# Attention over two kinds of keys: the wait for a sequence's values moves from its first scores to its first value products

## The diff under test

A second semaphore per buffer, val_in, takes the completions of the values' loads. It is an earlier stage's semaphore used on: tile_in has been counted to 32 for each of 4 groups by then, and val_in counts on from there, 16 for each load. seq_in now counts keys and queries alone, 32 per sequence. The first scores of a sequence wait for seq_in, the first value products for val_in. The order in which the loads are issued is as before.

```diff
         seq_in, mask_in = ([sig(f"{n}{p}") for p in range(2)] for n in ("seq_in", "mask_in"))
+        val_in = [tile_in[n].later(32 * GROUPS, 16) for n in range(2)]
...
             def load_values(s):
                 p = s % 2
-                sp.dma_start(val_sb[p][0:KT_W, 0:3, :], v_mid[s]).then_inc(seq_in[p].sem, 16)
+                sp.dma_start(val_sb[p][0:KT_W, 0:3, :], v_mid[s]).then_inc(val_in[p].sem, 16)
...
                 s, m = divmod(M, CT)
                 if m == 0:
-                    pe.wait_ge(seq_in[s % 2].sem, 48 * (s // 2) + 48)
+                    pe.wait_ge(seq_in[s % 2].sem, 32 * (s // 2) + 32)
                     pe.wait_ge(lat_keys.sem, s + 1)
...
                 s, m = divmod(M, CT)
                 if m == 0:
                     pe.wait_ge(v_set.sem, s + 1)
+                    pe.wait_ge(val_in[s % 2].sem, val_in[s % 2].at(s // 2))
                 pe.wait_ge(pT_act.sem, 2 * M + 2)
```

## What the kernel has to compute

```python
h = jnp.concatenate([x, latents], axis=1)            # 361 context rows + 100 latents
q = (latents @ q_w + q_b).reshape(b, k_len, NH, DH)
kv = (h @ kv_w + kv_b).reshape(b, p + k_len, NH, DH, 2)
kmat, v = (kv[..., 0], kv[..., 1])
attn = jnp.einsum('bkhd,bnhd->bhkn', q, kmat) / DH   # scores
attn = jnp.where(full_mask[:, None, None, :], attn, -jnp.inf)
attn = jax.nn.softmax(attn.astype(jnp.float32), axis=-1)
attn_out = jnp.einsum('bhkn,bnhd->bkhd', attn, v)    # value products
attn_out = attn_out.reshape(b, k_len, H) @ out_w + out_b + residual
```

## The kernel as it stood

| | |
|---|---|
| time, median of three runs (lowest, highest) | 1856.88 us (1851.34, 1861.51) |
| the profiled execution's own time | 1851.87 us |
| its span | 1850.0 us |
| TensorE matmul (PE) busy | 1665.4 us, 90% of the span |
| VectorE (DVE) busy | 1040.6 us, 56% |
| ScalarE (ACT) busy | 710.4 us, 38% |
| GpSimd (POOL) busy | 520.7 us, 28% |
| scores, line 1041: busy, mean, idle before | 69.6 us, 613 ns, 40.4 us |
| one load of values, of keys | 744.0 KB, 728.0 KB |
| share of DMA val_sb<-v_mid in the chain that ended last | 10% |

### Profiler output for the unedited kernel

How to read it: one execution, slowest core, us unless ns; L and a number is a source line. 1 busy time by engine, 2 the same in 40 slices (tenths; PEclk the granted TensorE clock), 3 DMA queues, 4 the chain that set the end, 5 groups by cost and what they waited for, 6 DMA issues and landing times.

```text
span 1850.0 us, 26815 instructions
## 1 busy us (share of the span) xinstructions
PE 1665.4 (90%) x10608; PEld 1298.8 (70%) x10608; DVE 1040.6 (56%) x1788; ACT 710.4 (38%) x1487; POOL 520.7 (28%) x262
## 2 busy tenths in 40 slices
PE   4799999599999999989898877898998879999998
PEld 2678879366666666567787774666665558888998
DVE  3535624577788788757546534666777734322221
ACT  2343342322222233224324335677877723211211
POOL 0513404577877777700000011010100001111121
PEclk7698897699999999989998888999999979999999
DMA  4021122724334333321211214434334340102010
GB/s 162 18 90 47 69 80 79 253 88 139 110 115 140 111 117 113 98 92 53 90 53 36 97 52 134 111 92 110 96 110 116 133 172 1 72 1 71 0 36 18
DMA packets 115042, 165.27 MB, mean 89 GB/s; under 512 B 25072, under 2 KB 95344, under 8 KB 114928
## 3 DMA queue, kind: packets, MB, share of 16 engines
q1 hardware_dynamic: 113120, 162.07, 27.6%
q10 hardware_dynamic: 1808, 1.62, 0.3%
HBM read 106.78 MB, written 56.89 MB: 88 GB/s over the span
## 4 chain that ended last, share of the span: by engine, by line
PE 69%; DMA 12%; issue 8%; DVE 6%; POOL 3%; ACT 2%; SPq 0%; DVEq 0%; POOLq 0%; ACTq 0%
PE ps_all L728 17%; PE ps_all L729 15%; PE ps_all L730 15%; DMA val_sb<-v_mid 10%; PE ps_all L1126 2%; PE ps_all L828 2%; PE ps_all L816 2%; PE ps_all L1052 2%; PE ps_all L1041 2%; PE ps_all L1067 2%; POOL mixed_raw L1556 1%; PE ps_all L817 1%; DVE ring L1739 1%; DMA res_in<-x_mid 1%; DMA v_mid<-v_out 1%
## 5 line engine op out<-in xcount | busy, mean ns | idle before, releaser
L1607 POOL TENSOR_TENSOR ring<-ring,rec_in 128x1600 f32<-128x1600 f32 x64 | 232.7, 3636 | 105.5 <-DVE ring L1739 105.5
L1739 DVE TENSOR_TENSOR_SCAN ring<-rec_in,ps_all 128x400 f32<-128x400 f32 x256 | 238.7, 974 | 8.5
L1888 DVE CUSTOM_DVE_ANT_0 masked_s<-ps_all,mask_r 100x472 f32<-100x472 f32 x256 | 155.3, 645 | 98.5 <-PE ps_all L1041 98.5
L1457 ACT ACTIVATE probs<-masked_s,row_min 100x472 f32<-100x472 f32 x256 | 174.3, 682 | 75.2 <-DVE row_min L1888 73.9
L1730 DVE TENSOR_TENSOR ps_all<-rec_in,ps_all 128x792 f32<-128x792 f32 x128 | 124.5, 973 | 112.4 <-ACT ps_all L1274 112.4
L1642 POOL TENSOR_TENSOR hid_hi<-hid,one 128x400 fp32r<-128x400 f32 x64 | 54.6, 854 | 355.1 <-ACT hid L1526 355.1
L1956 DVE TENSOR_TENSOR hid_lo<-hid,hid_hi 128x400 fp32r<-128x400 f32 x64 | 36.8, 575 | 200.7 <-POOL hid_hi L1642 200.7
L1526 ACT ACTIVATE hid<-ps_all,vec 128x400 f32<-128x400 f32 x64 | 38.0, 594 | 258.7 <-PE ps_all L730 258.7
L1556 POOL TENSOR_TENSOR mixed_raw<-mixed_raw,ext 128x1600 f32<-128x1600 f32 x16 | 67.7, 4264 | 204.4 <-DVE mixed_raw L1693 204.4
L1052 PE MATMUL ps_all<-heads_sb,probs 100*124 100x100 f32 x1024 | 116.0, 258 | 3.1 <-DVE pT L1893 1.2
L1052 PEld LDWEIGHTS ps_all<-heads_sb,probs 100*124 100x124 f32 x1024 | 101.5, 144 | 15.7 <-issue 5.4
(11 more groups left out here) (286 smaller groups left out, 4214.0 us busy)
## 6 DMA issues: line engine op xcount, KB each, us to landing
rec_mid<-rec_out SPq DMA_DIRECT2D x16, 800.0 KB, 3.6
rec_in<-rec_mid SPq DMA_DIRECT2D x16, 800.0 KB, 4.6
v_mid<-v_out SPq DMA_DIRECT2D x48, 248.0 KB
val_sb<-v_mid SPq DMA_DIRECT2D x16, 744.0 KB
k_mid<-k_out SPq DMA_DIRECT2D x64, 182.0 KB, 3.4
key_sb<-k_mid SPq DMA_DIRECT2D x16, 728.0 KB
ctx_raw<-ctxT SPq DMA_DIRECT2D x16, 722.0 KB, 8.2
w_raw<-w_mlp SPq DMA_DIRECT2D x8, 1024.0 KB, 10.7
```

What stands on the lines that cost most here:

```text
L1457: af(probs[M % 2 * 4 + a][0:LEN, 0:KEYS], masked_s[a][0:LEN, :], ACT.Exp, bias=row_min[0:LEN, M % 2, a:a + 1], scale=-1.0, accum_out=row_s ...
L1607: tt(ring[U % RING], ring[U % RING], spread(rec_in[T % CT][:, 2, :], 1, 4), ALU.mult).then_inc(weighed.sem, 1)
L1739: last = v.tensor_tensor_scan(ring[U % RING][:, i, :], w, bank[i][:, 0:GT], 0.0, ALU.mult, ALU.add)
L1888: v.tensor_tensor_reduce(masked_s[a][0:LEN, :], bank[a][0:LEN, 0:KEYS], mask_r[s % 2][0:LEN, :], 1.0, MASKED, ALU.add, ALU.min, accum_out= ...
```

## Measured

The kernel now needs 1.7% less time.

The changed kernel takes 1822.44 us (median of 6 runs, 1817.16 to 1827.18) against 1856.41 us for the kernel before: a ratio of 0.9827, 95% interval 0.9806 to 0.9848, or 34 us less. The lines that follow stand one or two lower in the changed file: the scores are line 1042, the transposes 1053, the value products 1069.

What follows compares the result with a forecast made beforehand. TensorE sets attention's pace, 64 steps of 4.98 us unheld. Savings of 23.5, 10 and 6 us summed to 40; sequence times gave 21.5 plus 6. It took 32 us between them: 1825 us, range 1813 to 1838.

Steps and rivals of the forecast that it cites:

- The later waits: Scores of later sequences in attention: 13 waits for the load of values should go, 23.5 us.
- The slow-step term: Attention, behind a wait: a step of 6.53 us instead of 4.98, at perhaps half the boundaries, 10 us more.
- The first wait: Very first scores of attention: 6 of 12.7 us saved, as keys and queries lie ahead of the values on the queue.
- What came back as other waits: Attention: part of the idle time returns as waits on VectorE and ScalarE; no size of its own.
- The sums: Attention's gain reckoned two ways: 40 us from waits and slow steps, 21.5 plus 6 from sequence times; 32 us taken between.
- Its other sum: Attention: 13 sequences took 280.5 us, would take 259 at 4.98 us a step; gain 21.5 us, plus 6 at the start.
- the two parts: Attention: savings at the first sequence's wait (6 us) and at the later sequences (23.5 and 10 us), added together.
- The new wait: Before the first value products of a sequence: two steps more room than the old wait missed, so no cost.
- The way to end slower: Denser attention granted 0.87 of the clock, not 1.00: busy TensorE grows about 42 us, to 1867 us; slower given 0.02.

## Looking back

### Why the prediction was right

The main cause of the 34 us is that TensorE no longer stands still at the first scores of a sequence for a load that those scores do not read. That idle time was 36.2 us in 14 places before, and in the profile after it is 0; with the wait put back in front of the scores and all else of the change kept, the kernel took 1859.88 us. The forecast was 1825 us and the measured time 1822.44, but its terms did not all have their sizes.

- **The later waits.** The forecast gave 23.5 us for the 13 later waits and 10 us more for slow steps behind them. With these waits alone moved the kernel took 1828.91 us, some 24 us less than the kernel before (1852.63 us beside it). From the first scores to the first matmul behind attention the profiles differ by 24.5 us. The slow-step term was mis-sized. There were six such steps of about 6.5 us, but an unheld first step of a sequence takes 5.46 us (5.19 us late in the stage), not the 4.98 that the forecast took for it, so each cost 1.0 to 1.3 us. And behind some of the short waits (1.64, 0.73 and 0.79 us), where the clock had stayed at 1.00, the first step took 4.97 us, half a microsecond less than unheld: the wait was paid back in part. Over sequences 2 to 15 (counted from 0), the steps that held the waits became 21.5 us shorter (those that lead to the first scores), the steps behind them 3.4 us (first and second steps together, before minus after).

The kernel before, two scores at such a short wait, then the transposes right behind a longer wait and one step later:

```profile
1243.50 1.05 PE L1041 MATMUL ps_all<-key_sb,q_sb 32*100 32x472 f32 x8 [1.64 <-DMA val_sb<-v_mid]
...
1248.47 1.05 PE L1041 MATMUL ps_all<-key_sb,q_sb 32*100 32x472 f32 x8
...
1266.69 1.54 PE L1052 MATMUL ps_all<-heads_sb,probs 100*124 100x100 f32 x8
...
1272.93 0.85 PE L1052 MATMUL ps_all<-heads_sb,probs 100*124 100x100 f32 x8
```

Its windows around the two (the third figure from the end is the granted clock):

```profile
1237.00:1259.00 22.00, 20.35 (x260) 14.19 (x260) 16.59 (x56) 16.87 (x48) 0.52 (x1) 1.00 0.36 99
1259.00:1281.00 22.00, 19.85 (x244) 14.58 (x241) 15.04 (x49) 14.92 (x42) 0.52 (x1) 0.92 0.44 103
```

The scores take 1.05 us right behind a wait of 1.64 us, and the next come 4.97 us later. At 1265.27 us, behind a wait of 2.15 us, they took 1.27 us, and the transposes that followed 1.54 us instead of 0.85: for a while TensorE had the lower of its two clocks, 1.2 instead of 2.4 GHz. The Trainium skill, "TensorE: Matmul & The Clock Gate", under "HAM oscillation — how this bites in real kernels", describes TensorE losing its full clock through waits for DMA. The trace agrees in that the window with this wait showed a granted clock of 0.92 (1259 to 1281 us before), and such a stretch without waits for loads 1.00 (1208 to 1230 us after).

- **The first wait.** The forecast saved 6 of its 12.7 us, for keys and queries that lie ahead of the values on the queue. It saved 10.2: what is left are 2.52 us, and they are not for the keys. The chain of waits of the changed kernel shows what ended them:

```profile
1111.22 7.09 DMA mask_i<-mask
1118.40 1.00 DVE mask_r L1868
...
1120.15 1.91 PE ps_all L1042 x8
```

The first scores of all also wait for VectorE's copy of the latents' values (val_sb, line 1873), and VectorE makes it after it has converted the mask (line 1868). So the first scores now wait for the mask's load. The profile names this copy and no load of keys or queries as what ended the wait, so those had landed by then. The term was sized by a guess, as no row of the profile before told when the keys land.

- **What came back as other waits.** The forecast expected part of the idle time to return as waits on VectorE and ScalarE, without a size. It did. The scores' waits for VectorE's row minima grew from 4.2 to 7.2 us, the transposes' waits for ScalarE's copies (pT) from 0.8 to 4.9 us, 7.1 us together. In the kernel before they were:

```profile
PE ps_all L1041 <- DVE row_min L1888: 4.2, 8, 0.6
PE ps_all L1052 <- ACT pT L1463: 0.8, 2, 0.5
```

The longest of the new ones for ScalarE, 0.7 us each, stand at two steps in which ScalarE also converts latents for later sequences (1.52 us at 1187.48 and at 1268.64 us); these steps took 5.9 us where they had taken 4.98.

- **The sums.** The start was forecast too small by 4 us and the later part too large by 9 us, so what the forecast had summed to 40 us came out as 10.2 + 24.5 = 34.7 us in the two profiles; that the two errors offset each other in part was luck. Its other sum set 13 sequences of four unheld steps, 259 us, against the 280.5 us that they took before. They took 260.6 us after, so the unheld time was well judged. But that count of 280.5 us starts right behind the second wait and leaves out its 4.1 us, so 21.5 + 6 us should have been 21.5 + 4.1 + 6 = 31.6 us. The 32 us that it chose between its two sums was near for that reason too.

- **Do the two parts add up?** The forecast summed them. With the first wait alone moved, the kernel took 1857.52 us, no gain against before (ratio 1.0004): the start came 10 us sooner, but in its profile the later waits, still there, were 31.3 us instead of 23.5 and the 64 steps took 11 us more. With no later wait left, the same start was worth 11.9 us (1819.71 against 1831.65 us on one chip). Why the loads of values took longer in that profile is not shown, and it need not be the early start: with all waits put back in front of the scores, the first one too, the 64 steps took 350.0 us against 351.9 here, and that kernel took 1859.88 us. So that the start's gain did not show is measured; that the later waits took it back is argued.

- **The new wait.** Forecast at nothing, and it is nothing: no row names it. With only one step of room instead of two the kernel took 1824.16 us, with one wait for values of 5.5 us, at the first sequence.

- **The way to end slower**, a lower clock in a denser stretch, did not come about: the stage's granted clock rose from 0.95 to 0.98. Its price was worked out too low: 320 us of busy TensorE at 0.87 of the clock take 320 / 0.87 = 368 us, 48 us more and not 42. And the stage before did not have the clock of 1.00 from which that sum set out, but 0.95.

The values got a count of their own, and not just a lower one to wait for on the old semaphore, to which all three loads added. The Trainium skill, "DMA: Bandwidth & Descriptors", under "Why a DMA increments its semaphore by 16 and not by 1", says of a load's count that "an intermediate value does not tell you which bytes have" landed, so 32 of the old 48 would not have told that keys and queries were there. No run here waited for a part of a count.

### What to carry to other kernels

Split a wait that counts several loads by who reads them, and let each reader wait for its own. The price of such a wait is the idle time in front of the waiting engine (36.2 us here), not the load's share of the chain of waits (10% of 1850 us, 185 us), since the chain runs through a load for its whole flight, while the engine works on. Parts of one change to the waits of a pipeline need not add up when timed alone: an early start showed no gain against the kernel before (at most 4 us by its interval) while later waits were left, and 12 us once they were gone.

### What was not expected of the hardware

The same load of 744 KB on the same queue arrived, where a wait shows the landing, 11.6 to 17.3 us after its issue in the later sequences (11.6 to 15.9 us in the kernel before, up to 17.3 us in the one with the first wait alone moved). Behind six of the waits for it in the kernel before, the next step also ran slow, 6.5 us instead of 5.46. The two kernels that still waited for it at each later sequence spread over 19 us in ten runs each (1842.73 to 1861.85, and 1849.34 to 1868.58); the one that waited for it at the first sequence alone over 10 us in six (1824.79 to 1834.93). In the kernels without the later waits the steps repeated to some hundredths of a microsecond: from issue to scores 11.71 to 11.75 us in each of the sequences 2 to 11 (counted from 0) of the changed kernel.
